# A selective scan in 32 units on one Trainium2 chip: units regrouped, eight state buffers, and a tail split by direction

**Trace summary.** The page is one execution under the profiler, slowest core; times in us unless marked ns, Lnnn a source line. Parts: engine busy times, 40 slices in busy tenths (PEclk is TensorE's granted clock), DMA queues, the critical chain, the costliest instruction groups (busy, mean ns, idle before and its releaser), DMA issues.

```text
span 153.9 us, 1509 instructions; the slowest of 8 cores (149.1 to 153.9 us)
## 1 busy us (share of the span) xinstructions
PE 122.1 (79%) x410; PEld 52.4 (34%) x410; DVE 124.7 (81%) x133; ACT 84.8 (55%) x164; POOL 94.8 (62%) x55
## 2 busy tenths in 40 slices
PE   7987989939994999659986577876884889659971
PEld 7874634304331233122331112312221332216751
DVE  2170787999999999999977999999599999995111
ACT  3178797892789166954272964365445633810241
POOL 7000000004979996999996099999938999991000
PEclk9999999995999999996999999998799599999999
DMA  2910003689992999988999499993000000000000
GB/s 57 182 80 0 0 0 137 85 134 250 236 257 39 197 282 291 364 189 216 235 260 307 99 191 249 280 262 88 2 0 0 2 0 21 0 0 0 0 0 17
DMA packets 6616, 19.27 MB, mean 125 GB/s; under 512 B 1232, under 2 KB 1616, under 8 KB 6608
## 3 DMA queue, kind: packets, MB, share of 16 engines
q1 hardware_dynamic: 5456, 17.09, 45.3%
q10 hardware_dynamic: 1152, 2.10, 3.8%
HBM read 16.95 MB, written 2.23 MB: 125 GB/s over the span
## 4 chain that ended last, share of the span: by engine, by line
POOL 27%; PE 27%; issue 20%; ACT 12%; DMA 7%; DVE 4%; ACTq 1%; POOLq 0%; DVEq 0%
POOL state L1030 24%; PE ps_y L538 6%; PE ps_dec L395 6%; DMA c_rep<-c_stage 6%; POOL x_in L1038 3%; ACT ps_dec L858 2%; PE ps_w L502 2%; PE ps_w L481 2%; DVE state L1228 1%; PE ps_u L517 1%; DMA c_stage<-c_rows 1%; PE ps_y L528 1%; DVE x_in L1217 1%; ACT L921 1%; ACT c_rows L818 1%
## 5 line engine op out<-in xcount | busy, mean ns | idle before, releaser
L1030 POOL TENSOR_TENSOR state<-state,c_rep 128x1024 f32<-128x1024 f32 x31 | 72.2, 2363 | 33.6 <-DMA c_rep<-c_stage 33.3
L1228 DVE TENSOR_TENSOR_SCAN state<-ps_dec,x_in 128x1024 f32<-128x1024 f32 x32 | 72.4, 2275 | 0.9 <-ACT ps_dec L858 0.8
L858 ACT ACTIVATE ps_dec<-step,a_neg 128x510 f32<-128x510 f32 x60 | 38.7, 678 | 21.9 <-DVE state L1228 20.5
L538 PE MATMUL ps_y<-state,packed 128*64 128x512 f32 x128 | 33.8, 652 | 7.9 <-POOL state L1030 7.9
L1217 DVE TENSOR_TENSOR x_in<-ps_u,b_rep 128x1024 f32<-128x1024 f32 x25 | 30.0, 1203 | 3.6 <-PE ps_u L517 3.6
L517 PE MATMUL ps_u<-whole,packed 128*128 128x512 f32 x40 | 22.5, 646 | 8.8 <-DVE x_in L1217 8.8
L1038 POOL TENSOR_TENSOR x_in<-du,b_rep 128x1024 f32<-128x1024 f32 x7 | 16.5, 2356 | 10.2 <-ACT du L843 10.2
L538 PEld LDWEIGHTS ps_y<-state,packed 128*64 128x64 f32 x128 | 8.2, 144 | 29.9 <-POOL state L1030 15.4
L395 PE MATMUL ps_dec<-warm_zero 128*128 128x128 f32 x84 | 14.0, 316 | 1.1 <-DVE warm_zero L1076 1.1
L517 PEld LDWEIGHTS ps_u<-whole,packed 128*128 128x128 f32 x40 | 6.8, 196 | 21.9 <-issue 19.4
L395 PEld LDWEIGHTS ps_dec<-warm_zero 128*128 128x128 f32 x84 | 13.1, 227 | 3.1 <-DVE warm_zero L1076 1.1
(11 more groups left out here) (161 smaller groups left out, 134.1 us busy)
## 6 DMA issues: line engine op xcount, KB each, us to landing
c_rep<-c_stage SPq DMA_DIRECT2D x16, 512.0 KB, 11.7
b_rep<-b_stage SPq DMA_DIRECT2D x14, 512.0 KB, 10.1
b_stage<-b_rows ACTq DMA_DIRECT2D x4, 256.0 KB, 7.6
c_stage<-c_rows ACTq DMA_DIRECT2D x4, 256.0 KB, 5.9
packed<-in_packed SPq DMA_DIRECT2D x1, 875.0 KB, 6.9
packed<-in_packed SPq DMA_DIRECT2D x1, 129.0 KB, 3.0
xa<-in_x_t SPq DMA_DIRECT2D x2, 64.0 KB, 2.5
out<-ofin SPq DMA_DIRECT2D x2, 64.0 KB, 1.7
```

The lines of the kernel that those rows point to most:

```text
L538: last = mm(ps_y[ROWS * u.q:ROWS * (u.q + 1), :], w("ident2"), state[(n + i) % H_RING][:, m, :], start=False, stop=(u.j == STEPS - 1 and m ...
L858: last = f(later(ps_dec[n % 2][:, HALF * m:HALF * (m + 1)]), later(taken), ACT.Exp, scale=a_neg[:, at:at + 1])
L1030: tt(held, held, c_rep[u.k % 2][:, PER * u.j:PER * (u.j + 1), :], ALU.mult).then_inc(products, 1)
L1228: v.tensor_tensor_scan(state[n % H_RING][:, :, :].rearrange("p m t -> p (m t)"), ps_dec[n % 2][:, :], x_in[n % X_RING][:, :, :].rearrange( ...
```

**Timings so far.**

- time, median of 3 runs: 155.35 us (154.01 to 155.51)
- profiled execution: 155.74 us
- its slowest core, span: 153.9 us (the others 149.1 to 151.6)
- VectorE busy: 124.7 us, 81%
- TensorE busy: 122.1 us, 79%
- GpSimd busy: 94.8 us, 62%
- ScalarE busy: 84.8 us, 55%

**Reference program.**

```python
def step(state, inp):
    dt_t, B_t, C_t, u_t = inp
    dA = jnp.exp(dt_t[:, :, None] * A)
    state = dA * state + dt_t[:, :, None] * B_t[:, None, :] * u_t[:, :, None]
    y = jnp.einsum('bin,bn->bi', state, C_t)
    return (state, y)
...
y = ys.transpose(1, 0, 2) + hs * Dp
y = y * jax.nn.silu(gate)
return y @ W_out.T
...
h = x + mamba_mixer(rmsnorm(x, rms_w1), ...)
return rmsnorm(h, rms_wf)
...
o = (out[0] + out[1][:, :, ::-1] + out[2][:, ::-1] + out[3][:, ::-1, ::-1]) / 4.0
return layernorm(o, ln_w, ln_b)
```

**Patch.** Units are ordered so that the channel group changes twice in a run of eight and not four times, and `ps_u` is loaded three times in a run (before: five). GpSimd makes the inputs of units 4 and 5 of every run (eight units), placed ahead of the products of units 2 and 3; their copy of dt u is taken from the second channel group. The state ring has eight buffers, and sums of a pair of units are issued one to five units later. C rows are loaded ahead of B rows at the start, and in pairs later. The units 30 and 31 are laid out direction first, with scan, product and sum done in halves; the last half sum goes to `ps_u` and is gated and projected by itself. The tail's layer norm is done with pixels in the rows: mean and weight folded into the two matrices, variance by a reduction on VectorE, and two fused multiply-adds as the last step. Image 0's and the first half of image 1's norm work is merged or moved by some units, and single buffers replace some double ones.

```diff
-X_RING, H_RING = 4, 6
-POOL_INPUTS = (6, 10, 14, 18, 22, 26, 30)
+X_RING, H_RING = 4, 8
+ORDER = ((0, 0), (0, 1), (1, 0), (1, 1), (1, 2), (1, 3), (0, 2), (0, 3))
+PAIR = (0, 1, 0, 1, 2, 3, 2, 3)
+POOL_INPUTS = tuple(RUN * k + s for k in range(2 * IMAGES) for s in (4, 5))
...
-        self.j = self.s // SPLIT
-        self.q = (self.s + self.j) % SPLIT
+        self.q, self.j = ORDER[self.s]
...
-        return self.s == 0 or self.s % 2 == 1
-
-    def du_loads(self):
-
-        return (RUN // 2 + 1) * self.k + 1 + (self.s + 1) // 2
+        return self.s in (0, 2, 6)
...
             load_weights()
+            load_c(0, 0)
             load_b(0, 2)
-            load_c(0, 0)
+            load_c(0, 1)
             load_b(0, 3)
-            load_c(0, 1)
             load_c(0, 2)
             load_c(0, 3)
             for k in range(1, 2 * IMAGES):
-                for j in range(STEPS):
-                    load_b(k, j)
-                    load_c(k, j)
+                for pair in range(2):
+                    for j in (2 * pair, 2 * pair + 1):
+                        load_b(k, j)
+                    for j in (2 * pair, 2 * pair + 1):
+                        load_c(k, j)
...
+            def sum_states(first):
+
+                pair = (first, first + SPLIT)
+                pe.wait_ge(products, first + SPLIT + 1)
                 for m in range(PER):
-                    for i in range(SPLIT):
-                        u = Unit(n + i)
-                        last = mm(ps_y[ROWS * u.q:ROWS * (u.q + 1), :], w("ident2"), state[(n + i) % H_RING][:, m, :],
-                                  start=False, stop=(u.j == STEPS - 1 and m == PER - 1), tile_position=(0, ROWS * u.q))
+                    for n in pair:
+                        u = Unit(n)
+                        last = mm(ps_y[ROWS * u.q:ROWS * (u.q + 1), :], w("ident2"), state[n % H_RING][:, m, :],
+                                  start=False, stop=(u.s == RUN - 1 and m == PER - 1 or u.s == RUN - 3 and m == PER - 1),
+                                  tile_position=(0, ROWS * u.q))
...
+            def sum_part(n, d):
+
+                u = Unit(n)
+                last_one = n == UNITS - 1
+                if d == 1 and last_one:
+                    pe.wait_ge(last_part, 1)
+                else:
+                    pe.wait_ge(first_parts, 1 + 2 * d + last_one)
+                for m in range(PER):
+                    last = mm((ps_y, ps_u)[d][ROWS * u.q:ROWS * (u.q + 1), L * d:L * (d + 1)], w("ident2"),
+                              by_direction(flat(state[n % H_RING][:, :, :]))[:, m, d, :],
+                              start=(d == 1 and m == 0 and not last_one), stop=(last_one and m == PER - 1),
+                              tile_position=(0, ROWS * u.q))
+                if last_one:
+                    last.then_inc(sums, 1)
...
+            def hid_last():
+
+                pe.wait_ge(yg_last_done, 1)
+                mm(w1[C:, L:2 * L], packed[0:ROWS, START["w_out"]:START["w_out"] + C], ordered(yg_last[:, :], DIRS - 1),
+                   start=False, stop=True).then_inc(hid_mm, 1)
...
+            def out_means(b, weights, bank, counted):
+
+                pe.wait_ge(hln_done, 2 * b + 1)
+                pe.wait_ge(hnorm_done, 2 * b + 1)
                 for k in range(CHUNKS):
-                    last = mm(w0[:, L + C * k:L + C * (k + 1)], onorm[:, 128 * k:128 * (k + 1)], w_fin[:, :],
-                              start=True, stop=True)
-                last.then_inc(ofin_mm, 1)
+                    for h in range(2):
+                        last = mm(bank[:, C * k:C * (k + 1)], hnorm[:, L * h + 128 * k:L * h + 128 * (k + 1)], weights[:, :],
+                                  start=(h == 0), stop=(h == 1))
+                last.then_inc(counted, 1)
...
-            pe.wait_ge(scans, UNITS - 1)
-            warm(8)
-            sum_states(UNITS - 2)
-            hid_start(1, 1)
-            warm(1)
-            hid(1, 1)
+                    hid(1)
+                if n == 30:
+                    hid_mean(1)
+
+            sum_late(UNITS - 4)
+            sum_late(UNITS - 3)
+            for d in range(2):
+                sum_part(UNITS - 2, d)
+                sum_part(UNITS - 1, d)
+            hid(2)
+            hid_last()
             warm(4)
-            hid_mean(1, 1)
+            hid_mean(2)
             warm(3)
-            out_means(1)
-            warm(2)
-            out_square(1)
-            warm(2)
-            out_final(1)
+            out_centred(1)
+            out_scaled(1)
...
-                until = RUN * k + (6 if k == 0 else 2)
+                until = RUN * k + 4
...
+            def product_part(n, d, i):
+
+                u = Unit(n)
+                pool.wait_ge(part_scans, i + 1)
+                pool.wait_ge(c_loaded[u.k % 2][u.j], 16 * (u.k // 2 + 1))
+                held = state[n % H_RING][:, d, :].rearrange("p (m t) -> p m t", m=PER)
+                tt(held, held, part(c_rep[u.k % 2][:, PER * u.j:PER * (u.j + 1), :], d), ALU.mult).then_inc(first_parts, 1)
...
-            for n in range(UNITS - 1):
-                if n + 3 in POOL_INPUTS:
-                    scan_input(n + 3)
+            for n in range(UNITS - 2):
+                if n % RUN == 2:
+                    scan_input(n + 2)
+                if n % RUN == 3:
+                    scan_input(n + 2)
                 product(n)
                 if n == 3:
                     step_times_u(0, 1)
-                if n == 10:
+                if n == 11:
                     step_times_u(1, 0)
-                if n == 16:
+                if n == 18:
                     step_times_u(1, 1)
+            product_part(UNITS - 2, 0, 0)
+            product_part(UNITS - 1, 0, 1)
+            product_part(UNITS - 2, 1, 2)
...
+            def scan_part(n, d):
+
+                dve.wait_ge(inputs, n + 1 - on_pool(n))
+                dve.wait_ge(decays, n + 1)
+                if n >= H_RING:
+                    dve.wait_ge(sums, Unit(n - H_RING).sums_before())
+                v.tensor_tensor_scan(state[n % H_RING][:, d, :], ps_dec[n % 2][:, HALF * d:HALF * (d + 1)],
+                                     x_in[n % X_RING][:, d, :], 0.0,
+                                     ALU.mult, ALU.add).then_inc(part_scans, 1)
...
+            def gated_last():
+
+                dve.wait_ge(sums, 2 * IMAGES * STEPS)
+                v.tensor_tensor(grid(yg_last[:, :]), grid(ps_u[0:ROWS, L:2 * L]), grid(gate[1][0:ROWS, 1, :])[:, ::-1, :], ALU.mult
+                                ).then_inc(yg_last_done, 1)
+
+            def hid_norm(i):
+
+                dve.wait_ge(hinv_done, i + 1)
+                dve.wait_ge(hid_mm, i + 1)
+                at_least(dve, ocen_mm, (i + 1) // 2)
+                v.tensor_tensor(hnorm[:, hid_cols(i)], w1[:, hid_cols(i)], hln[:, hid_cols(i)], ALU.mult).then_inc(hnorm_done, 1)
+
+            def out_variance(b):
+
+                dve.wait_ge(osq_done, b + 1)
+                at_least(dve, oln_done, b)
+                v.tensor_reduce(ovar[:, :], osq[:, :, :], AX.X, ALU.add).then_inc(ovar_done, 1)
+
+            def out_final(b):
 
                 dve.wait_ge(oinv_done, b + 1)
-                dve.wait_ge(ocen_done, b + 1)
-                at_least(dve, ofin_mm, b)
-                v.tensor_tensor(onorm[0:C, :], ocen[:, :], w0[0:C, 0:L], ALU.mult).then_inc(onorm_done, 1)
+                dve.wait_ge(oscaled_mm, b + 1)
+                at_least(dve, stored, 16 * b)
+                for k in range(CHUNKS):
+                    v.scalar_tensor_tensor(ofin[:, k, :], scaled(b)[:, C * k:C * (k + 1)], oinv[:, k:k + 1], w("ln_b"),
+                                           ALU.mult, ALU.add).then_inc(ofin_done, 1)
...
-            for n in range(UNITS):
+            for n in range(UNITS - 2):
...
+            for d in range(2):
+                for n in (UNITS - 2, UNITS - 1):
+                    scan_part(n, d)
+            product_part(UNITS - 1, 1)
+            hid_norm(1)
             gated(1, 1)
-            hid_norm(1, 1)
-            out_norm(1)
+            gated_last()
+            hid_norm(2)
+            out_variance(1)
+            out_final(1)
```

More of the change, by code:

```diff
@@ L75, in __init__, with sums_before, last_unit, du_loads @@
         self.b, self.h = divmod(self.k, 2)
-        self.j = self.s // SPLIT
-        self.q = (self.s + self.j) % SPLIT
+        self.q, self.j = ORDER[self.s]
         self.cols = slice(HALF * self.h, HALF * (self.h + 1))
     def loads(self):
-        return self.s == 0 or self.s % 2 == 1
-    def du_loads(self):
-        return (RUN // 2 + 1) * self.k + 1 + (self.s + 1) // 2
+        return self.s in (0, 2, 6)
+    def sums_before(self):
+        return STEPS * self.k + PAIR[self.s] + 1
+def last_unit(k, j):
+    return RUN * k + max(s for s in range(RUN) if ORDER[s][1] == j) + 1
+def du_loads(n):
+    return sum(Unit(i).loads() for i in range(n + 1))
 STEP, DU = 0, 1
@@ L138, in build @@
```

(106 more changed lines are left out.)

286 lines of the change are left out of this document (124 added, 162 removed).

**Outcome.** Slower: a run takes 2.2% more time than it did.

The changed kernel took 158.31 us (median of 4 runs, 157.81 to 158.66) beside 154.83 us before: a ratio of 1.0224, with a 95% interval of 1.0158 to 1.029. It is slower, by about 3.5 us; whether by more than 2% is open. Times are medians of all executions, while a ratio and its interval leave out those in which a die of four cores ran longer at a lower granted clock, so a ratio is not always the quotient of the two times beside it.

The account below looks back on a forecast made before the run. The prediction took VectorE to bound the kernel where the change acts, and the tail to be one chain. Its sum was 155.35 - 3 - 2 - 2 = 148.4 us, taken as 149.0 for new waits, range 146.0 to 152.5 us.

Parts of the forecast that it names:

- 3 us to gain in the units: Units: 1.2 us of input moved off VectorE plus 3.5 us of waits, less 1.5 us of new waits, about 3 us less.
- 4 in the tail: Tail: 2 us less from the halves of the last units and 2 us less from the new layer norm.
- C rows first: Start: GpSimd begins earlier than 36.86 us, which keeps its lag short but does not itself shorten VectorE's sequence; no separate size.
- some 3.5 us of old waits: Units: with three loads of `ps_u` in a run for five, most VectorE waits of 0.93 and 1.79 us go.
- new ones for GpSimd: Units: the scan of a run's second GpSimd-input unit may wait some 0.3 us, over four runs 1 to 1.5 us.
- GpSimd never holds up a scan: Kernel before: GpSimd runs behind VectorE, which bounds the kernel where the change acts, and never holds up a scan.
- The part behind the hidden state's norm: Tail's layer norm: two TensorE steps and a ScalarE copy dropped, short reduction added, tiny tiles for logarithm and exponential: 2 us less.
- The part ahead of it: Tail after the scans: halves leave about half of the 1.79 us last product, full pair of sums and gate: 2 us less.
- The strongest way to a slower kernel: Units: GpSimd lags by two products, VectorE waits 2 to 3 us per run, 8 to 10 us in all: 157 us.
- The chance of 0.04: Whole kernel: the chance given to slower, beside 0.90 for faster by over 1% and 0.06 for within 1%.

**Why the prediction was wrong.**

Forecast was 149.0 us, faster; measured was 158.31 us beside 154.83, slower by 2.2% (1.6 to 2.9). The sum had 3 us to gain in the units and 4 in the tail; on a typical core the units took 8.7 us more and the tail 3.1 less.

**The main cause: the order of the first loads, with the new order of units.** It accounts for the kernel being slower than before: of the 9.3 us between forecast and measured time it gives back 2.6. The prediction said that C rows first let GpSimd begin earlier and keep its lag short. That step failed. It looked at the first set of C rows only. In the old order units 0 and 1 share a pair of states, so one set served two products; in the new order unit 1 has the next pair, and its C rows were third in the queue, behind B rows wanted only at unit 4. GpSimd did begin 0.8 us earlier (35.2 for 36.0, medians of the eight cores), then stood 1.8 to 4.2 us ahead of its second product, which started at 41.1 us for 38.3, and what is queued on it (the inputs of units 4 and 5, dt u of the next half) was late; scan 8 started at 61.1 us, where it had been 57.1. With those C rows moved up one place and nothing else changed the kernel took 155.76 us beside 155.45, a ratio of 1.0032 (0.9988 to 1.0077): the loss in the time of the slowest core is gone. The typical core (the median of the eight spans) went from 155.6 to 152.7 us, with 150.5 before, so there some 2 of 5 us are left. With GpSimd's inputs put one product earlier instead, the softplus put later, or both, the slowest core stayed at 158.1 to 159.4 us; with the inputs earlier the typical core still came down to 153.1, as both edits end VectorE's waits for those inputs.

**The waits of VectorE in the units.** The step said that some 3.5 us of old waits would go, and that new ones for GpSimd would cost 1 to 1.5 us. The first half read one core: the slowest, with 4.2 us idle, while the median core idled 1.2 us. On a typical core there was hardly anything to win: its waits for `ps_u` came to 1.0 us before and after, and only the second run of units got shorter, by 0.8 us. On the slowest core they fell from 3.0 to 1.3 us. The second half named GpSimd's inputs, which cost 3.3 us on a typical core and not 1 to 1.5, and no other new wait. The softplus maximum (4.0 us on a typical core) and the gate right behind its sums (1.5 us) were new waits too. The change had brought each of these steps on VectorE one unit closer to the matmuls it hangs on: the gate had stood one unit behind its sums and now stands in the same unit. The statement that GpSimd never holds up a scan was true before and stopped being true; the chain of before already had 24% in its products.

**Why the rest did not come back.** With the loads in order the units still took 113.0 us (27.2 to 140.2) beside 107.9; by runs of eight units the loss is 0.7, -1.0, 2.8 and 2.7 us. Moving one step only moved the wait. With the softplus one unit later TensorE stood 3.8 to 5.2 us for it, and what was queued behind was late; with the gate one unit later TensorE stood 4.87 us for the gate ahead of the convolution, and the kernel took 160.19 us. TensorE's queue hands a wait on. The Trainium skill, in PSUM — Partial Sum Buffer, section Engine vs sequencer instructions, says that matmuls start and complete in program order; the traces agree: with the softplus later and GpSimd's inputs earlier, sums that had their operands stood for 3.78 us behind a spread that had not. The prediction had no term for TensorE's queue. The order of the two programs fits this. Before, two units lay between a half's last sums and the skip product (the term with D that opens the next `ps_y`), which waits for the gate, and now there is one; in the second half of the second image the softplus lost one unit of three in the same way. A step of VectorE moved inside such a gap only chooses which engine waits. No run widened the gaps, so this is argued and not shown: the remaining 5 us, more than the load order cost, are located in the traces but not traced to one line of the change.

**The clock.** With the loads in order TensorE stood for 2.6 to 3.4 us near 120 us. Behind that wait its granted clock on core 1 was 0.50, the lower of its two levels (1.2 GHz), and then 0.62 over a set of eight sum matmuls, which took 3.0 to 3.7 us on the eight cores. With ten idle matmuls in that wait the clock was 1.00 and the set took 1.94 us. The last scan then ended 1.3 us earlier, and the last run of units took 23.9 us, not 25.7 (23.0 before the change), but the time fell by 0.5 us at most and the typical core's span not at all (152.7 and 152.6 us), since GpSimd's products ended last. So the lower clock adds to this wait but does not begin it.

**The tail.** Here the mechanism was right and the size a little off. From the last scan's end to the end the time fell by 3.1 us on a typical core (15.4 to 12.3), where 4 were forecast. The part behind the hidden state's norm took 7.2 us before (143.19 to 150.4 on core 2) and 5.5 after (151.41 to 156.9), 1.7 less for 2. The part ahead of it gained 1.4 for 2: the half sums wait for GpSimd's last half product, which ends 0.5 us behind the last scan, and not for VectorE's, which took 1.04 us and not half of 1.79.

**The other side.** The strongest way to a slower kernel was named as VectorE waiting 2 to 3 us in each run for GpSimd's inputs, with 157 us. The total was near by luck; the mechanism was right in a part. These waits came in two of four runs of units and cost 3.3 us on a typical core, not 8 to 10; most of it came from C rows that landed late, which the prediction had not named. Waits for the softplus and for sums cost more, and the total stayed near 157 us since the slowest core no longer lay so far above the typical one. The chance of 0.04 was far too low for a change that moves so many steps of four engines against each other.

**What to carry to other kernels.**

When units are reordered, write down for the first few which transfer each of them waits for, on every engine, and load in that order; the second load matters as much as the first. Before counting idle time as a gain, read it on all cores: what only the slowest one shows is not there for the others to win. In a kernel of in-order queues that wait for each other, a step moved on one engine has to be moved on the engine that feeds it and on the one behind it, or the wait only changes its name.

**What the runs showed of the hardware.**

With the C rows moved up and ten idle matmuls ahead of one set of sums, VectorE's last half product took 0.93 to 0.96 us on six cores and 2.18 or 2.19 us on two, while GpSimd multiplies at the same time; GpSimd's three half products took 4.16 to 4.19 us where VectorE's was short, and 3.71 to 3.75 where it was long. GpSimd and VectorE on core 0, then VectorE on core 1, of that kernel:

```profile
136.67 3.75 POOL L1089 TENSOR_TENSOR state<-state,c_rep 128x512 f32<-128x512 f32 x3
...
138.77 2.19 DVE L1308 TENSOR_TENSOR state<-state,c_rep 128x512 f32<-128x512 f32 x1
```

```profile
139.35 0.95 DVE L1308 TENSOR_TENSOR state<-state,c_rep 128x512 f32<-128x512 f32 x1
```

On core 0 VectorE's product ends 0.54 us after GpSimd's last one, at 140.96 for 140.42 us. In the changed kernel on core 2 it took 1.04 us and ended at 145.67, 0.55 us after GpSimd's last at 145.12. So the long product looks like a wait for GpSimd's instruction and then some 0.55 us of work: one of the two engines waits for the other's instruction, they don't share the speed. The Trainium skill, in SBUF — State Buffer, section SBUF: two separate sides, says that VectorE's operations with two SBUF inputs and GpSimd's take one shared port pair as an exclusive lock; the traces agree, as the 1.24 us by which VectorE's long product exceeds its short one fit one half product of GpSimd (3.71 us for three).
